# Moving the second expert loop into the slots of the merged mLSTM stage, half of its row scaling on GpSimd

**Profiler page.** The page is one execution under the profiler, slowest core; times in us unless marked ns, Lnnn a source line. Parts: engine busy times, 40 slices in busy tenths (PEclk is TensorE's granted clock), DMA queues, the critical chain, the costliest instruction groups (busy, mean ns, idle before and its releaser), DMA issues. The chain is left out here.

```text
span 1644.8 us, 31998 instructions
## 1 busy us (share of the span) xinstructions
PE 1442.6 (88%) x11861; PEld 979.1 (60%) x11918; DVE 926.4 (56%) x2531; ACT 750.9 (46%) x1991; POOL 636.2 (39%) x778
## 2 busy tenths in 40 slices
PE   5989999999987999979999967798999788649998
PEld 3545555555544666648889855566666566525555
DVE  5677777777664522222333323445656655569998
ACT  4756766777643222212222213334444443336666
POOL 2144344344323377753444434324555355500000
PEclk9999999999987999999999978998888766569999
DMA  4200110010004210111232212243324232056663
GB/s 151 84 27 21 34 33 28 21 40 14 8 8 184 77 47 18 49 47 41 86 88 67 67 35 91 82 145 97 109 78 124 76 94 75 29 197 239 247 219 131
DMA packets 120346, 135.96 MB, mean 83 GB/s; under 512 B 22216, under 2 KB 90996, under 8 KB 116096
## 3 DMA queue, kind: packets, MB, share of 16 engines
q1 hardware_dynamic: 113536, 123.31, 22.9%
q0 software_dynamic: 6656, 10.61, 2.0%
HBM read 91.73 MB, written 45.30 MB: 83 GB/s over the span
## 5 line engine op out<-in xcount | busy, mean ns | idle before, releaser
L741 PE MATMUL quad<-whhT,hT 128*128 128x384 f32 x384 | 154.8, 527 | 0.0
L891 POOL DMA_INDIRECT dispatched<-x2R,scatterR x128 | 125.0, 976 | 42.7 <-issue 41.0
L1001 DVE TENSOR_TENSOR hidden<-quad,silu 128x512 f32<-128x512 f32 x80 | 55.3, 692 | 134.7 <-ACT silu L905 134.2
L1134 POOL DMA_INDIRECT choice_out<-eout,home x80 | 80.7, 1009 | 129.3 <-DVE eout L1176 117.1
L1185 DVE TENSOR_TENSOR ehid<-quad,esilu 128x512 f32<-128x512 f32 x80 | 55.3, 692 | 126.3 <-ACT esilu L1158 126.3
L1564 POOL TENSOR_TENSOR fac<-ms,minus_half 128x32 f32<-128x32 f32 x16 | 87.4, 5460 | 93.2 <-DVE ms L1867 93.2
L905 ACT ACTIVATE silu<-quad 128x512 f32<-128x512 f32 x80 | 47.8, 598 | 162.1 <-PE quad L1044 162.0
L1158 ACT ACTIVATE esilu<-quad 128x512 f32<-128x512 f32 x80 | 47.8, 597 | 161.4 <-PE quad L1210 161.4
L2187 ACT ACTIVATE relu<-quad 128x512 bf16<-128x512 f32 x192 | 105.2, 596 | 33.2 <-PE quad L2273 18.8
L294 POOL TENSOR_SCALAR rs<-sq_sum 128x4 f32<-128x4 f32 x48 | 12.8, 268 | 249.9 <-ACT squares L389 249.9
L1033 PEld LDWEIGHTS pair_s<-shared_w,hidden 128*128 128x128 f32 x640 | 83.9, 191 | 38.7 <-issue 35.6
(11 more groups left out here) (317 smaller groups left out, 3527.2 us busy)
## 6 DMA issues: line engine op xcount, KB each, us to landing
scb<-scores_by_expert SPq DMA_DIRECT2D x32, 1024.0 KB, 6.9
choice_out<-clear SPq DMA_DIRECT2D x16, 512.0 KB, 9.1
gb<-choice_out SPq DMA_DIRECT2D x16, 512.0 KB, 3.8
dispatched<-x2TR SPq DMA_DIRECT2D x13, 400.0 KB, 4.6
xg<-dispatched SPq DMA_DIRECT2D x40, 130.0 KB, 2.2
pin<-in_ctx_dram SPq DMA_DIRECT2D x64, 64.0 KB, 2.4
xin<-in_x_dram SPq DMA_DIRECT2D x16, 256.0 KB, 2.9
xres<-in_x_dram SPq DMA_DIRECT2D x16, 256.0 KB, 2.9
```

The source lines that it names most:

```text
L741: nc.tensor.matmul(gates[:, j, P:4 * P], turned[:, j * P:(j + 1) * P], whhT[:], start=False, stop=False, skip_group_check=True)
L891: nc.gpsimd.indirect_dma_start(out=dispatched, out_offset=bass.IndirectOffsetOnAxis(ap=scatterR[:, k, t:t + 1], axis=0), in_=x2R[:, t, :], ...
L1134: nc.gpsimd.indirect_dma_start(out=choice_out, out_offset=bass.IndirectOffsetOnAxis(ap=home[r % GROUPS][:, t:t + 1], axis=0), in_=eout[r % ...
```

**Starting point.**

- median of three executions: 1651.61 us (1647.93 to 1655.27)
- the profiled execution, its own time: 1646.54 us
- span of its records: 1644.8 us
- mean granted clock of TensorE: 0.914
- PE, DVE, ACT, POOL busy: 88%, 56%, 46%, 39% of the span

**Task.**

```python
x = x + _L0_xattn_ref(_layernorm(x), ctx_1024, ...)
x = x + _L0_ffn_ref(_layernorm(x), ...)                       # routed experts and a shared FFN
x = x + _L1_xattn_ref(_layernorm(x), ctx_1024, ctx_1024, ...) # mLSTM, 8 heads
x = x + _L1_ffn_ref(_layernorm(x), ...)

# mLSTM, per head
log_D = where(ltr, cs - cs.T, -inf) + ig.T
D = exp(log_D - max(log_D)); C = (q @ k.T / sqrt(DH)) * D
h = C / (maximum(abs(C.sum(-1)), exp(-max_log_D)) + EPS) @ v; h = h * rsqrt(mean(h*h) + 1e-6)

# experts of the second layer
scores = sigmoid(xf @ gate_w.T); _, sel = top_k(scores + expert_bias, 2)
routed_in = (xf[token_ids] * scores_sorted[:, None])          # a row is scaled ahead of its expert
h = square(relu(routed_in.bf16 @ w_up.bf16)); routed_out = h.bf16 @ w_down.bf16
shared_out = square(relu(xf @ shared_w_up.T)) @ shared_w_down.T
out = sum over the two experts of a token + shared_out
```

**Modification.** The last stage and its border are gone. The merged stage is 33 slots long, and slots 17 to 32 hold one chunk of the expert loop each, its 14 steps laid between the mLSTM pieces of the same slot. Rows of experts 0 to 3 are scaled on VectorE, those of experts 4 to 7 on GpSimd. For chunks 0 to 5 the up products rotate over two banks and the down products have one; later chunks get four and two. The score tiles have one buffer each, and the expert loop's tiles lie in places that other tiles of the stage have left. The experts' weights are loaded and cast in slots 9 to 14, in two parts through one staging place, where before it was slots 18 to 21. In slots 0 to 16 some turning pieces on TensorE go behind the shared FFN's down products. At the borders of all stages the barrier of the engines is left out and semaphores are cleared just ahead of the next block; weights and first rows of the first layer's expert stage are loaded at the end of the dispatch stage.

```diff
         def end_phase(scopes=1):
-            nc.clear_and_free_semaphores(list(phase_sems))
+            retired.extend(phase_sems)
             phase_sems.clear()
-            nc.all_engine_barrier()
...
+        def clear_retired():
+            nc.clear_and_free_semaphores(list(retired))
+            retired.clear()
...
+                for b in range(2):
+                    load_expert(sp, b, b)
+                sp.wait_ge(s_scat, 16 * 2 * TILES)
+                for b in range(2):
+                    sp.dma_start(xg[b][:], rows(dispatched, b)).then_inc(s_xg[b], 16)
...
+        EXPERT = CHUNKS + 1
+        N_SLOTS = EXPERT + CHUNKS
+        PREPARED = 3 * JS // PER_SLOT + 1
...
+        WIDE = VALUED + CHUNKS - EXPERT
+        def hid_bank(n):
+            ring = [gate_one, up_one] if n < WIDE * KA else [gate_one, up_one, bank_s[0], bank_s[1]]
+            back = len(ring) if n >= WIDE * KA + len(ring) or n < WIDE * KA else 2
+            return ring[n % len(ring)], n + 1 - back
...
+                def last_experts_scaled(e):
+                    pool.wait_ge(d_row[e % 3], 16 * (e // 3) + 16)
+                    pool.wait_ge(d_sc[1], 16 * e + 16)
+                    if e >= 2:
+                        pool.wait_ge(s_eup, KA * (e - 1))
+                    for k in range(HALF):
+                        nc.gpsimd.tensor_tensor(xsc[e % 2][:, HALF + k, :], scb[1][:, k, :], xeb[e % 3], ALU.mult).then_inc(s_far, 1)
...
+                def first_expert_scaled(e, k):
+                    if k == 0:
+                        v.wait_ge(d_row[e % 3], 16 * (e // 3) + 16)
+                        v.wait_ge(d_sc[0], 16 * e + 16)
+                    nc.vector.tensor_tensor(xsc[e % 2][:, k, :], scb[0][:, k, :], xeb[e % 3], ALU.mult).then_inc(s_near, 1)
...
+                for s in range(EXPERT, N_SLOTS):
+                    e, new, valued, normed, gated = s - EXPERT, s - ARGUED, s - VALUED, s - NORMED, s - GATED
                     for at in range(KA):
+                        expert_up(e, at)
+                        if at == 0 and some(new):
+                            arguments(new, 0)
+                        if at == 1 and group(s, TAIL) >= 0:
+                            turn_rows(group(s, TAIL))
+                        if at == 2 and some(valued):
+                            values(valued, 0)
+                        if at == 3 and group(s, ROUTED + 1, RC) >= 0:
+                            turn_scores(group(s, ROUTED + 1, RC))
+                        if at == 4 and some(new):
+                            arguments(new, 1)
+                            products(new, 0)
+                        if at == 5 and some(gated):
+                            expert_gates(gated)
+                        if at == 6 and some(new):
+                            arguments(new, 2)
+                        if at == 8 and some(valued):
+                            values(valued, 1)
+                        if at == 9 and some(normed):
+                            turn_expert_rows(normed)
+                        if at == 10 and some(new):
+                            arguments(new, 3)
+                            products(new, 1)
+                        if at == 12 and group(s, TAIL) >= 0:
+                            turn_floors(group(s, TAIL))
                         if at >= LAG:
+                            expert_down(e, at - LAG)
+                        elif e > 0:
+                            expert_down(e - 1, KA - LAG + at)
```

More of the change, by code:

```diff
@@ L824, in program, with rows, load_expert @@
         phase.append(ctx.enter_context(ExitStack()))
+        rg = two("rg", [P, HR]); ru = two("ru", [P, HR]); rd = two("rd", [P, JR, D])
+        xg = two("xg", [P, 2, DX])
+        s_ew = [lasting_sem(f"expert_weights_loaded{b}") for b in range(2)]
+        s_xg = [lasting_sem(f"rows_loaded{b}") for b in range(2)]
+        def rows(dram, k):
+            return dram.rearrange("(k t p) d -> k p t d", t=2, p=P)[k]
+        def load_expert(sp, e, b):
+            sp.dma_start(rg[b][:], ins["L0_ffn_rg"][e]).then_inc(s_ew[b], 16)
+            sp.dma_start(ru[b][:], ins["L0_ffn_ru"][e]).then_inc(s_ew[b], 16)
+            sp.dma_start(rd[b][:], ins["L0_ffn_rd"][e].rearrange("(j p) d -> p j d", p=P)).then_inc(s_ew[b], 16)
+        phase.append(ctx.enter_context(ExitStack()))
         ranks = sb("ranks", [P, TILES, NE])
@@ L851, in program @@
         BLANKS = 2 * TOKENS // (2 * CT * P)
+        clear_retired()
         with nc.Block() as block:
@@ L1061, in program @@
         phase.append(ctx.enter_context(ExitStack()))
-        rg = two("rg", [P, HR]); ru = two("ru", [P, HR]); rd = two("rd", [P, JR, D])
-        xg = two("xg", [P, 2, DX]); xgT = two("xgT", [P, GROUP])
+        xgT = two("xgT", [P, GROUP])
         esilu = two("esilu", [P, 2 * GROUP]); ehid = four("ehid", [P, 2, GROUP]); eout = two("eout", [P, 2, D])
-        s_ew = [sem(f"expert_weights_loaded{b}") for b in range(2)]
-        s_xg = [sem(f"rows_loaded{b}") for b in range(2)]
         s_xgt = sem("rows_turned"); s_xgc = sem("rows_turned_copied")
@@ L1084, in expert_pairs_in_turn @@
             body(NE // 2 - 1, False, True)
-        def rows(dram, k):
-            return dram.rearrange("(k t p) d -> k p t d", t=2, p=P)[k]
+        clear_retired()
         with nc.Block() as block:
@@ L1091, in _ @@
             def _(sp):
[L1092 to L1101, removed]
                 for r in range(2, KG):
@@ L1107, in _ @@
                     sp.wait_ge(s_edn, KG * i - GROUPS)
-                    weights(2 * i, 0)
+                    load_expert(sp, 2 * i, 0)
                     for r in range(KG):
@@ L1111, in _ @@
                             sp.wait_ge(s_edn, KG * i)
-                            weights(2 * i + 1, 1)
+                            load_expert(sp, 2 * i + 1, 1)
                         sp.wait_ge(s_xgt, KG * i + r - 1)
@@ L1277, in program @@
         gate_w = sb("gate_w", [P, NE]); ebias = sb("ebias", [P, NE]); erank = sb("erank", [P, RT, NE])
-        gb = two("gb", [P, 2, W]); ct = two("ct", [P, CT, D]); ckT = two("ckT", [P, W]); qn = sb("qn", [P, CT, D]); qT = two("qT", [P, W])
+        both = sb("both", [P, 2, 2, W]); gb = [both[:, b] for b in range(2)]
+        ct = two("ct", [P, CT, D]); ckT = two("ckT", [P, W]); qn = sb("qn", [P, CT, D]); qT = two("qT", [P, W])
         dst = two("dst", [P, CT, 6]); dmv = two("dmv", [P, CT, 2]); dvar = two("dvar", [P, CT]); drs = two("drs", [P, CT]); dsh = two("dsh", [P, CT])
@@ L1294, in program @@
         eoh = [sb(f"eoh{k}", [P, RT, NE]) for k in range(2)]; etop = sb("etop", [P, RT]); erk = sb("erk", [P, RT])
+        HALF, LAG = NE // 2, 3
+        scb = [x2TR[:, FIRST_SHARED:FIRST_SHARED + HALF, :], shared_w[:, 0:HALF * W].rearrange("p (e w) -> p e w", e=HALF)]
+        xeb = [x2TR[:, CHUNKS - 2, :], x2TR[:, CHUNKS - 1, :], sb("xeb_third", [P, W])[:]]
+        xsc = [late[:].rearrange("p k w -> p (k w)").bitcast(BF16).rearrange("p (e w) -> p e w", e=NE),
+               both[:].rearrange("p b k w -> p (b k w)").bitcast(BF16).rearrange("p (e w) -> p e w", e=NE)]
+        pieces = [t[:].rearrange("p j d -> p (j d)").bitcast(BF16) for t in (ct[0], ct[1], qn)] + [ckT[0][:].bitcast(BF16)]
+        pieces = [t[:, W * k:W * k + W] for t in pieces for k in range(2)]
+        relu, hid = pieces[0:LAG], pieces[LAG:2 * LAG + 1]
+        srelu = [sb(f"srelu{k}", [P, W]) for k in range(KS)]
+        yout = [shared_w[:, 2 * HS + W * b:2 * HS + W * b + W].rearrange("p (j d) -> p j d", j=CT) for b in range(2)]
         gate_one, up_one, down_one, turn_one = bank_r, bank_hn, bank_xn, bank_z
@@ L1322, in program @@
         s_ewz = sem("l_expert_weights_zeroed"); d_up = sem("l_expert_weights_loaded"); s_ecast = sem("l_expert_weights_cast")
+        s_eup = sem("e_up_multiplied"); s_relu = sem("e_relu"); s_esq = sem("e_squared"); s_ssq = sem("e_shared_squared")
+        s_near = sem("e_first_experts_scaled"); s_far = sem("e_last_experts_scaled")
+        s_eout = sem("e_down_multiplied"); s_y = sem("e_out_ready"); d_y = [sem(f"e_stored{b}") for b in range(2)]
+        d_row = [sem(f"e_rows_loaded{k}") for k in range(3)]; d_sc = [sem(f"e_scores_loaded{h}") for h in range(2)]
+        s_estage = sem("l_expert_weights_staged")
         UNITS, PER_SLOT = JS * (CHUNKS - FIRST_SHARED), 3
@@ L1350, in program @@
         FILLS = []
-        for s in range(N_SLOTS):
+        for s in range(EXPERT, N_SLOTS):
+            FILLS += [("rows", group(s, TAIL))] if group(s, TAIL) >= 0 else []
+            FILLS += [("scores", group(s, ROUTED + 1, RC))] if group(s, ROUTED + 1, RC) >= 0 else []
+            FILLS += [("egates", s - GATED)] if some(s - GATED) else []
+            FILLS += [("xe", s - NORMED)] if some(s - NORMED) else []
+            FILLS += [("cm", group(s, TAIL))] if group(s, TAIL) >= 0 else []
+        LAST_FILLS, FILLS = FILLS, []
+        for s in range(EXPERT):
             FILLS += [("egates", s - GATED)] if some(s - GATED) else []
```

(196 more changed lines are left out.)

219 lines of the change are left out of this document (48 added, 171 removed).

**Predicted.** TensorE was to set the pace of the merged slots: 276 us against 323 saves 47, borders 5 and perhaps 2; 1647 less 54 is 1593, plus 2 for weights' staging gives 1595 us, range 1568 to 1630.

**After the run.** New time over old: 0.9951, so close to no change.

The changed kernel takes 1638.53 us in the median (1627.61 to 1646.31) against 1647.16 us for the kernel before on the same chips. The ratio is 0.9951, with a 95% interval of 0.9935 to 0.9966: 0.5% faster, about 9 us, where 52 us were forecast.

The account below looks back on a forecast made before the run.

Parts of the forecast that it names:

- GpSimd takes four multiplies a chunk: Expert chunks: four multiplies moved to GpSimd take 2.7 us off VectorE and cost 5.1 us there, fitting in any slot.
- TensorE then sets the pace: Merged slots: with multiplies moved, TensorE rather than VectorE bounds the work; the last five slots take 11.3 us each.
- Slots 17 to 21: First five merged slots: 10.2 + 12.5 us of TensorE and some 3 us of waits, 26 each, 130.
- Slots 22 to 32: Rest of merged stage: slot 22 takes 20 us, slots 23 to 27 about 70, the last five 56.
- The borders, 7 us: Stage borders: earlier rows for the first expert stage save 5 us, barriers left out perhaps 2.
- The rival: Merged slots: two-bank ring makes each step wait for ScalarE, clock stays low; 366 us, so 1685 us; slower 0.07.

**Why the prediction was wrong.**

The main cause of the small gain is the placing of four of a chunk's eight multiplies on GpSimd. While GpSimd multiplies, VectorE's instructions with both inputs in SBUF, its multiplies and squares of 0.68 and 0.42 us, take up to 1.1 us longer each. With those multiplies put back on VectorE and nothing else changed, the merged kernel took 1609.1 us, 0.978 of the kernel before, against 1638.5 us and 0.995 with the change: 29 us of the 38 that merging and borders can give were lost to it.

- **GpSimd takes four multiplies a chunk, which takes 2.7 us off VectorE and costs 5.1 us on GpSimd, and that fits in any slot.** This step failed. The 5.1 us was about right (5.1 to 6.3 us for four), and GpSimd had the time. What was put at nothing is what it does to VectorE: in one chunk of the late slots four instructions of 0.68 and 0.41 us became 1.48 to 1.79 us, over 4 us added against 2.7 us taken off. Moved alone, in the kernel before, the same four multiplies raised a chunk from 11.2 to 14.2 us and the kernel by 44 us (one execution).

- **TensorE then sets the pace, 11.3 us in each of the last slots.** It didn't: TensorE waited for squares from VectorE (2.0 and 2.7 us in one chunk) and was then granted a lower clock, 0.85 over three late chunks where it had 1.00. VectorE in turn stood idle for what TensorE delivered late: it was busy 12.8 of 15.7 us. A late chunk took about 16 us. With GpSimd's multiplies cut from 512 to 32 columns a chunk took 10.7 to 10.8 us, and with all multiplies on VectorE 11.2.

- **Slots 17 to 21, the first five with both kinds of work, at 26 us, 130 in all.** This held. From the first expert product (1316.3 us) to the output of chunk 4 are 130 us, and 125 to the first product of chunk 5. The two banks did no visible harm. Here TensorE has the mLSTM pieces to do while VectorE is held up, and the hold-up costs nothing that shows: with and without GpSimd's multiplies the output of chunk 4 came at 1446.6 and 1446.2 us, 130 and 133 us behind the first expert product.

- **Slots 22 to 32 at 20 + 70 + 56 = 146 us.** From the output of chunk 4 to the end of the span they took 190.3 us, and 161.2 with all multiplies on VectorE. So 29 us of the miss are lost with GpSimd's multiplies, and 15 are a mis-sized term: without those multiplies the six slots in which the mLSTM runs out (outputs of chunks 4 to 10) took 105 us, where 90 were put down for them. Of these 15, 11 are two waits of TensorE, 5.4 us each, for a square that stood on VectorE behind the routing of four chunks' scores (the choice of each token's two experts), small instructions that take 5.7 us in a row; the sum had no term for it. With GpSimd's multiplies beside the routing the two waits were 8.7 and 7.5 us. The last five slots with the end of the program took 56 us without GpSimd's multiplies, as forecast, but at VectorE's pace and not at TensorE's, so only the number fits.

- **The borders, 7 us.** The wait ahead of the first layer's expert stage fell from 9.9 to 2.4 us, as the mechanism said. In the trace of the change the merged stage began 4.0 us earlier, in the traces of three variants with the same borders (all multiplies on VectorE, scores loaded once, GpSimd's multiplies cut to 32 columns) 8.0, 5.5 and 6.8 us. So 7 us is within what the traces show, which part 3 us from the spread between executions no better than that.

- **The rival, that the ring of two banks makes every step wait (1685 us).** It gave the first six slots 36 us each; they took 26 to 27. To the next five it gave 18, and they took 17.5 on average, but with all multiplies on VectorE and the same banks 15.7, so the number came near without the ring doing it.

The score loads have a part that the runs leave half open. With scores loaded once and the later loads left out, late chunks took 12.9 us on average where they took 16.0, and the kernel 1631.8 us in a single execution, which is within the spread of the changed kernel (1627.6 to 1646.3). So late loads seem to shift where GpSimd's multiplies fall in a slot, but without GpSimd's multiplies the same loads behind the same single buffers cost nothing that shows.

What the traces say of the hold-up: VectorE's instruction with one input from PSUM, the sum that makes a chunk's output, was spared in each of the five cases in which GpSimd multiplied beside it (at most 0.69 us). The lines of VectorE in one late slot after the change, while GpSimd multiplied from 1593.44 to 1599.19 us:

```profile
1593.63 1.36 DVE L2104 TENSOR_TENSOR ckT<-ct 128x512 bf16<-128x512 bf16 x1
1594.91 0.68 DVE L2111 TENSOR_TENSOR shared_w<-quad,x1R 128x512 f32<-128x512 f32 x1
1595.52 0.89 DVE L2104 TENSOR_TENSOR ct<-ct 128x512 bf16<-128x512 bf16 x1
1596.33 1.75 DVE L2098 TENSOR_TENSOR late<-x2TR,xeb_third 128x512 bf16<-128x512 f32 x1
1598.00 1.48 DVE L2104 TENSOR_TENSOR qn<-ct 128x512 bf16<-128x512 bf16 x1
1599.40 0.68 DVE L2098 TENSOR_TENSOR late<-x2TR,xeb_third 128x512 bf16<-128x512 f32 x1
```

The sum out of PSUM (L2111) takes its usual 0.68 us amid stretched neighbours, and at 1599.40 us, with GpSimd done, the multiply is back at 0.68. The routing shows the same on smaller tiles, with GpSimd at work from 1465.12 to 1470.19 us: two instructions with two inputs from SBUF (L2084 at 1465.13 us, L2085 at 1466.56) take 1.39 and 1.24 us where they take 0.29 alone, and the reduction with one input (L2086 at 1467.83) keeps its 0.28.
The Trainium skill's page "SBUF — State Buffer", section "Who interferes with whom", says that a DVE instruction with two SBUF inputs contends with a GpSimd instruction that reads SBUF, and that one with at most one SBUF input outside the 2-port modes does not. By that rule the squares and multiplies would be held and the output sum not, and the trace agrees: 1.48 to 1.79 us against 0.68. By the same rule of the Trainium skill GpSimd's power instruction, which reads SBUF too, would hold the squares; there the trace differs, with squares of 0.42 us inside one of 5.57 us, and no run here shows why.

**What to carry to other kernels.**

Before moving element-wise work from VectorE to GpSimd, count what GpSimd's instructions will take from VectorE's two-input ones, not only the room on either engine. Here 43 us moved off VectorE (16 chunks of 2.7) and VectorE ended 21 us busier. Such a move was free here only where another engine had other work to do, as in slots 17 to 21; where TensorE waits for VectorE the work is better left on it, and a merge of stages should be tried without the move first. In a trace, look at the mean of one instruction of unchanged form: a square of the same shape at 418 ns before and 660 ns beside GpSimd means that something holds it up, not that it has more to do.

**What the runs showed of the hardware.**

- A 128x512 GpSimd multiply and a 128x512 VectorE instruction with two SBUF inputs hold each other up: VectorE's grow by up to 1.1 us each (0.68 to 1.75, 0.42 to 1.48), GpSimd's took 1430 ns on average where a like addition took 1271. In one stretch four of each went through in 6.0 us.
- GpSimd's power instruction on 128x32 values, though 5.6 us long, did not do this: while one ran from 1486.13 us, squares took 0.42 us. So the length of the GpSimd instruction alone isn't what matters.

```profile
1486.13 5.57 POOL L1671 TENSOR_TENSOR fac<-ms,minus_half 128x32 f32<-128x32 f32 x1 [15.95 <-DVE ms L2033]
...
1489.02 0.42 DVE L2104 TENSOR_TENSOR ckT<-ct 128x512 bf16<-128x512 bf16 x1
```

- TensorE pays twice for a held VectorE: it waited 2.0 and 2.7 us in one chunk, and the eight matmuls behind these waits took 2.07 us, at a granted clock of 0.50 (1.2 GHz), where they took 1.16 at 1.00 (2.4 GHz).
